# Both halves of the heads in whole float32: v and ones as 64-column operands, two heads' outputs in the row halves of one bank

## What was changed

The list `WHOLE_STEPS` now names both halves of v, so every apply takes whole float32 probabilities and v. The apply's operands change shape: v (64 columns) and a constant tile of ones (64 columns) are separate stationary operands. Head 0 of the pair writes rows 0 to 63 and head 1 rows 64 to 127 of the same bank: columns 0 to 255 of the bank take the sums by v, columns 256 to 511 the softmax sums. A pair is then eight float32 matmuls of 64 columns, head 0 and head 1 in turn. VectorE reads the sums for its first transpose from PSUM itself, and one multiply over 128 rows takes the place of two over 64. From the order lists these steps are gone: ScalarE's eight "probs" and sixteen "den", VectorE's four "v" and one "probs", GpSimd's seven "probs"; TensorE's list is as before. The memset of the ones inside v becomes one of two 128 x 64 tiles.

```diff
-WHOLE_STEPS = [("v", 0)]
+WHOLE_STEPS = [("v", 0), ("v", 1)]
...
@@ -155,11 +152,13 @@
 
         qT = pair_of("qT", [128, NG, 2, T])
         kT = pair_of("kT", [128, NG, 2, M])
-
-        v = [sb(f"v_{half}", [128, JC, H // 2, 2, DH], F32 if ("v", half) in WHOLE else F32R) for half in range(2)]
+        v = [sb(f"v_{half}", [128, JC, H // 2, DH], F32 if ("v", half) in WHOLE else F32R) for half in range(2)]
         v_rest = sb("v_rest", [128, JC, H, DH], F32R)
         o_raw = sb("o_raw", [128, 4, T])
+
+        ones = {F32: sb("ones", [128, DH]), F32R: sb("ones_r", [128, DH], F32R)}
         den_T = sb("den_T", [128, T])
+        inverse = sb("inverse", [128, T])
         den_inv = sb("den_inv", [128, T // 32])
         oT = pair_of("oT", [128, NP, T])
 
@@ -193,7 +192,7 @@
 
         q_hi, k_hi, v_hi = event("q_hi", NG), event("k_hi", NG), event("v_hi", 4)
         xT_hi, x2T_hi = event("xT_hi", 1), event("x2T_hi", 1)
-        probs_hi, exp_done, den_copied = event("probs_hi", NP), event("exp_done", NP), event("den_copied", NP)
+        probs_hi, exp_done = event("probs_hi", NP), event("exp_done", NP)
         o_hi, downT_ready, inter_hi = event("o_hi", NU), event("downT_ready", 1), event("inter_hi", 4)
 
         q_lo, k_lo, v_lo = event("q_lo", NG), event("k_lo", NG), event("v_lo", 4)
@@ -376,9 +375,8 @@
                     pool.wait_ge(pool_const, 5)
                     pool.memset(as_f32(down_s[:, :, 3 * ER:3 * ER + 2]), 1.0)
                     pool.memset(as_f32(down_s[:, :, 3 * ER + 2:128]), 0.0)
-                    for half in range(2):
-                        last = pool.memset(v[half][:, :, :, 1, :] if whole_v(half) else as_f32(v[half][:, :, :, 1, :]), 1.0)
-                    last.then_inc(ones_set, 1)
+                    pool.memset(ones[F32][:, :], 1.0)
+                    pool.memset(as_f32(ones[F32R][:, :]), 1.0).then_inc(ones_set, 1)
                 elif what == "ctx":
                     pool.wait_ge(ctx_hi[b], 1)
                     wait_whole_keys(pool, b)
@@ -442,9 +440,7 @@
                     half, j = divmod(k, 2)
                     wait(act, v_mm, b, k)
                     wait(act, pv_mm, b - 1, 4 * half + 3)
-                    if b == 0 and k == 0:
-                        act.wait_ge(ones_set, 1)
-                    evac(v[half][:, j, :, 0, :], src.rearrange("p (h d) -> p h d", d=DH), v_hi)
+                    evac(v[half][:, j, :, :], src.rearrange("p (h d) -> p h d", d=DH), v_hi)
                 elif what == "probs":
 
                     wait(act, clipped, b, k)
@@ -456,14 +452,6 @@
                     wait(act, pv_mm, b, k - 2)
                     act.activation(exp_s[:, k % 2, :, :, :], s_ps[k % 2][:, :, :, :], ACT.Exp, scale=SCALE) \
                         .then_inc(exp_done, 1)
-                elif what == "den":
-
-                    wait(act, pv_mm, b, k)
-                    if b * NU + k // 2 >= 2:
-                        wait_o_lo(act, *divmod(b * NU + k // 2 - 2, NU))
-                    for h in range(2):
-                        last = act.activation(o_raw[64 * h:64 * h + 64, k % 4, :], o_ps[k % 2][64:128, h, :], ACT.Copy)
-                    last.then_inc(den_copied, 1)
                 elif what == "o":
                     wait(act, o_normed, b, 2 * k + 1)
                     wait(act, wo_mm, b - 1, IT - 1)
@@ -582,31 +570,41 @@
                     half = k // 4
                     wait_v(pe, b, 1 + 2 * half)
                     wait(pe, o_normed, b, k - 2)
-                    heads = [v[half][:, :, 2 * (k % 4) + h, :, :].rearrange("p j a d -> p j (a d)") for h in range(2)]
+                    if b == 0 and k == 0:
+                        pe.wait_ge(ones_set, 1)
+
+                    o_rows = [o_ps[k % 2][64 * h:64 * h + 64, 0, :] for h in range(2)]
+                    den_rows = [o_ps[k % 2][64 * h:64 * h + 64, 1, :] for h in range(2)]
+                    steps = [(j, h, 2 * (k % 4) + h) for j in range(JC) for h in range(2)]
                     if whole_v(half):
                         wait(pe, exp_done, b, k)
-                        for h in range(2):
-                            for j in range(JC):
-                                last = pe.matmul(o_ps[k % 2][:, h, :], heads[h][:, j, :], exp_s[:, k % 2, h, j, :],
-                                                 start=j == 0, stop=j == JC - 1)
+                        for j, h, head in steps:
+                            pe.matmul(o_rows[h], v[half][:, j, head, :], exp_s[:, k % 2, h, j, :],
+                                      start=j == 0, stop=False, skip_group_check=True)
+                        for j, h, head in steps:
+                            last = pe.matmul(den_rows[h], ones[F32][:, :], exp_s[:, k % 2, h, j, :],
+                                             start=False, stop=j == JC - 1, skip_group_check=True)
                         last.then_inc(pv_mm, 1)
                         continue
                     pe.wait_ge(probs_hi, SCALAR_PROBS.index((b, k)) + 1)
                     for part in range(2):
-                        for h in range(2):
-                            for j in range(JC):
-                                pe.matmul(o_ps[k % 2][0:DH if part else 2 * DH, h, :],
-                                          v_rest[:, j, 2 * k + h, :] if part else heads[h][:, j, :],
-                                          probs[0][:, k % 2, h, j, :], start=part + h + j == 0, stop=False,
-                                          skip_group_check=True)
+                        for j, h, head in steps:
+                            pe.matmul(o_rows[h], v_rest[:, j, 2 * k + h, :] if part else v[half][:, j, head, :],
+                                      probs[0][:, k % 2, h, j, :], start=part + j == 0, stop=False,
+                                      skip_group_check=True)
+                    for j, h, head in steps:
+                        pe.matmul(den_rows[h], ones[F32R][:, :], probs[0][:, k % 2, h, j, :],
+                                  start=False, stop=False, skip_group_check=True)
                     if (b, k) in VECTOR_PROBS:
                         pe.wait_ge(vector_lo, VECTOR_PROBS.index((b, k)) + 1)
                     else:
                         pe.wait_ge(gpsimd_lo, GPSIMD_PROBS.index((b, k)) + 1)
-                    for h in range(2):
-                        for j in range(JC):
-                            last = pe.matmul(o_ps[k % 2][:, h, :], heads[h][:, j, :], probs[1][:, k % 2, h, j, :],
-                                             start=False, stop=j == JC - 1, skip_group_check=True)
+                    for j, h, head in steps:
+                        pe.matmul(den_rows[h], ones[F32R][:, :], probs[1][:, k % 2, h, j, :],
+                                  start=False, stop=j == JC - 1, skip_group_check=True)
+                    for j, h, head in steps:
+                        last = pe.matmul(o_rows[h], v[half][:, j, head, :], probs[1][:, k % 2, h, j, :],
+                                         start=False, stop=j == JC - 1, skip_group_check=True)
                     last.then_inc(pv_mm, 1)
                 elif what in ("wo", "wo_end"):
 
@@ -788,20 +786,18 @@
                     sub(probs[1][:, k % 2, :, :, :], exp_s[:, k % 2, :, :, :], probs[0][:, k % 2, :, :, :], vector_lo)
                 elif what == "norm":
 
-                    slot = k % 4
-                    wait(dve, den_copied, b, k)
-                    dve.transpose(den_T[:, :], o_raw[:, slot, :]).then_inc(den_turned, 1)
+                    wait(dve, pv_mm, b, k)
+                    dve.transpose(den_T[:, :], o_ps[k % 2][:, 1, :]).then_inc(den_turned, 1)
                     wait(dve, den_turned, b, k)
                     dve.reciprocal(den_inv[:, :], den_T[:, 0:T:32]).then_inc(inverted, 1)
                     wait(dve, inverted, b, k)
-                    dve.transpose(o_raw[:, slot, :].rearrange("p (a b) -> p a b", b=32),
+                    dve.transpose(inverse[:, :].rearrange("p (a b) -> p a b", b=32),
                                   den_inv[:, :, None].to_broadcast([128, T // 32, 32])).then_inc(inv_spread, 1)
                     wait(dve, inv_spread, b, k)
-                    for h in range(2):
-                        rows = slice(64 * h, 64 * h + 64)
-                        last = dve.tensor_tensor(o_raw[rows, slot, :], o_ps[k % 2][0:64, h, :], o_raw[rows, slot, :],
-                                                 ALU.mult)
-                    last.then_inc(o_normed, 1)
+                    if b * NU + k // 2 >= 2:
+                        wait_o_lo(dve, *divmod(b * NU + k // 2 - 2, NU))
+                    dve.tensor_tensor(o_raw[:, k % 4, :], o_ps[k % 2][:, 0, :], inverse[:, :], ALU.mult) \
+                        .then_inc(o_normed, 1)
                 elif what == "o":
                     wait(dve, o_hi, b, k)
                     slot = 2 * (k % 2)
@@ -825,7 +821,7 @@
                     half, j = divmod(k, 2)
```

(2 more changed lines are left out.)

## What the kernel has to compute

```python
q, k, v = heads(layernorm(x) @ Wq), *heads(split(ctx @ Wkv))
sim  = clip(where(mask, q @ k.T * 64**-0.5, -max), -5, 5)
out  = softmax(sim) @ v                                  # per head
x    = x + tanh(g_xattn) * (out @ Wo + bo)
h    = layernorm(x)
top1 = argmax(h @ gate_W.T + gate_b)                     # one of 8 experts
inter = relu(h @ wi_W.T + wi_b + lora_B[top1] @ (lora_A[top1] @ h))
x    = x + tanh(g_ffn) * (inter @ wo_W.T + wo_b)
```

## The kernel as it stood

| | us |
|---|---|
| time, median of 3 runs | 131.59 (130.65 to 131.94) |
| the profiled execution's own time | 131.4 |
| its span on the slowest core (cores: 127.8 to 129.1) | 129.1 |
| TensorE busy (PE), in the span | 122.6 (95%) |
| TensorE weight loads (PEld) | 113.8 (88%) |
| VectorE busy (DVE) | 90.7 (70%) |
| ScalarE busy (ACT) | 76.4 (59%) |
| GpSimd busy (POOL) | 64.5 (50%) |

### Profiler output for the unedited kernel

One profiled execution on the slowest core, in us unless ns is written; L12 is line 12 of the kernel. 1 busy time (PEld: TensorE's weight loads), 2 busy tenths in 40 slices (PEclk: granted clock), 3 DMA queues, 4 the chain that ended last, 5 costly groups with the idle time before them and its releaser, 6 DMA issues.

```text
span 129.1 us, 2560 instructions; the slowest of 8 cores (127.8 to 129.1 us)
## 1 busy us (share of the span) xinstructions
PE 122.6 (95%) x966; PEld 113.8 (88%) x966; DVE 90.7 (70%) x192; ACT 76.4 (59%) x124; POOL 64.5 (50%) x63
## 2 busy tenths in 40 slices
PE   5976999999999999999999999999999999999991
PEld 5974997789989989999889998999899999999991
DVE  0335885269979959789999689899998985270711
ACT  3143758836878988859866656997797101103400
POOL 4230099870730699992169306799963706000000
PEclk9999999999999999999999999999999999999999
DMA  3989998800000000000003900000000000110011
GB/s 90 208 239 345 347 331 220 252 24 0 5 3 0 3 5 0 0 0 0 5 0 94 364 11 5 0 0 0 0 5 0 0 0 8 41 41 0 0 41 41
DMA packets 3883, 8.80 MB, mean 68 GB/s; under 512 B 560, under 2 KB 1072, under 8 KB 3872
## 3 DMA queue, kind: packets, MB, share of 16 engines
q1 hardware_dynamic: 3872, 8.65, 21.8%
HBM read 8.13 MB, written 0.52 MB: 67 GB/s over the span
## 4 chain that ended last, share of the span: by engine, by line
PE 69%; DVE 9%; DMA 7%; POOL 6%; ACT 4%; issue 2%; SPq 2%; DVEq 0%; ACTq 0%
PE o_ps L590 8%; DMA wk_in<-in_Wk 7%; PE s_ps L577 6%; PE g_ps L682 6%; PE o_ps L598 4%; PE g_ps L524 4%; POOL wv_lo L373 4%; PE g_ps L537 4%; PE g_ps L532 4%; PE s_ps L658 3%; PE g_ps L686 3%; PE g_ps L658 3%; DVE s_ps L783 3%; PE g_ps L554 2%; PE o_ps L608 2%; PE g_ps L547 2%
## 5 line engine op out<-in xcount | busy, mean ns | idle before, releaser
L783 DVE SCALAR_TENSOR_TENSOR s_ps<-s_ps,bound 128x1024 f32<-128x1024 f32 x16 | 19.4, 1227 | 4.7 <-PE s_ps L577 4.6
L390 POOL TENSOR_TENSOR probs_lo_part<-exp_s,probs_hi_part 128x1024 fp32r<-128x1024 f32 x7 | 16.9, 2415 | 5.5 <-ACT exp_s L457 5.5
L457 ACT ACTIVATE exp_s<-s_ps 128x1024 f32<-128x1024 f32 x16 | 16.4, 1023 | 0.1
L590 PE MATMUL o_ps<-exp_s,v 128*128 128x256 f32 x64 | 15.3, 382 | 0.0
L465 ACT ACTIVATE o_raw<-o_ps 64x256 f32<-64x256 f32 x32 | 12.2, 381 | 5.2 <-PE o_ps L590 3.8
L802 DVE TENSOR_TENSOR o_raw<-o_ps,o_raw 64x256 f32<-64x256 f32 x32 | 13.3, 417 | 0.8
L590 PEld LDWEIGHTS o_ps<-exp_s,v 128*128 128x128 f32 x64 | 11.7, 189 | 1.7
L395 POOL TENSOR_TENSOR oT_lo<-o_raw,oT_hi 128x512 fp32r<-128x512 f32 x7 | 9.0, 1293 | 5.9 <-ACT oT_hi L415 5.9
L452 ACT ACTIVATE probs_hi_part<-s_ps 128x1024 fp32r<-128x1024 f32 x8 | 8.2, 1026 | 2.0 <-DVE s_ps L783 1.9
L373 POOL TENSOR_TENSOR wv_lo<-wv_in,wv_hi 128x1024 fp32r<-128x1024 f32 x2 | 4.8, 2418 | 7.7 <-ACT wv_hi L415 7.7
L694 DVE TENSOR_TENSOR kT_lo<-g_ps,kT_hi 128x512 fp32r<-128x512 f32 x8 | 5.5, 690 | 3.5 <-ACT kT_hi L415 3.4
(11 more groups left out here) (141 smaller groups left out, 349.7 us busy)
## 6 DMA issues: line engine op xcount, KB each, us to landing
wq_in<-in_Wq SPq DMA_DIRECT2D x4, 256.0 KB, 9.5
wk_in<-in_Wk SPq DMA_DIRECT2D x4, 256.0 KB, 9.1
wv_in<-in_Wv SPq DMA_DIRECT2D x2, 512.0 KB, 9.9
wi_in<-in_wi SPq DMA_DIRECT2D x2, 512.0 KB, 9.3
wf_in<-in_wf SPq DMA_DIRECT2D x2, 512.0 KB, 10.3
wo_in<-in_Wo SPq DMA_DIRECT2D x2, 512.0 KB, 14.1
c_in<-in_ctxT SPq DMA_DIRECT2D x2, 257.0 KB, 9.7
x_s<-in_x SPq DMA_DIRECT2D x2, 256.0 KB, 6.4
```

What stands on the lines that cost most here:

```text
L390: pool.tensor_tensor(probs[1][:, k % 2, :, :, :], exp_s[:, k % 2, :, :, :], as_f32(probs[0][:, k % 2, :, :, :]), ALU.subtract).then_inc(gp ...
L457: act.activation(exp_s[:, k % 2, :, :, :], s_ps[k % 2][:, :, :, :], ACT.Exp, scale=SCALE) \
L590: last = pe.matmul(o_ps[k % 2][:, h, :], heads[h][:, j, :], exp_s[:, k % 2, h, j, :], start=j == 0, stop=j == JC - 1)
L783: dve.scalar_tensor_tensor(s, s, -LIMIT, limit.to_broadcast([128, 2 * JC, T]), ALU.max, ALU.min).then_inc(clipped, 1)
```

## A guess before measuring

The prediction took TensorE's own work to bound the kernel after the start. Its terms, 131.6 + 2.6 + 4.0 - 0.5, summed to 137.7 us; it predicted 137.5 us, range 133 to 142.

## On the chip

Slower: a run takes 4.2% more time than it did.

The kernel after takes 137.34 us (median of 4 runs, 136.38 to 139.39); the kernel before, in the same sets of runs, 131.76 us. The ratio is 1.042 (95% interval 1.033 to 1.051): slower, by some 5.6 us. The core medians of the two profiled executions are 128.3 and 134.3 us.

The account below looks back on a forecast made before the run.

Parts of the forecast that it names:

- A microsecond added to TensorE is a microsecond of the kernel; what the others lose buys nothing.: From the span's fourth slice on: TensorE's own work sets the time; freed work elsewhere buys only TensorE's waits, one listed, 0.2 us.
- If the column halves run side by side, eight matmuls of 64 columns cost what four of 128 did.: In each apply: eight 64-column float32 matmuls of a pair cost 1.73 us, so pairs already whole float32 lose nothing.
- the 161 us predicted for that case: Column halves not side by side: each pair takes 3.46 us, adding some 30 us to the kernel; chance 0.13.
- 2.6 us for eight split pairs that become whole.: In the split half's applies: eight pairs go from 1.41 to 1.73 us, each losing 0.32 us, 2.6 us in all.
- 0.25 us for entering and leaving, 16 times, 4.0 us.: At each of 16 pairs on TensorE: entering and leaving the column-halves mode costs 0.25 us, 4 us in all.
- 0.5 us back at the start.: At the kernel's start: the long memset of ones goes, which gives back 0.5 us.

## Looking back

### Why the prediction was right

The kernel became 5.6 us slower (137.34 us; 137.5 was predicted, range 133 to 142), and the main cause is TensorE's own work: its applies went from 25.1 to 30.0 us, on an engine that was busy nearly without a break from the first of them to the end.

- **"A microsecond added to TensorE is a microsecond of the kernel; what the others lose buys nothing."** Right, but for 0.7 us (below). VectorE, ScalarE and GpSimd lost 10, 20 and 18 us of busy time, and the kernel gained next to nothing by it: with the whole float32 form alone, which frees the second exponential and the subtractions for half the heads, it was 1.1% slower, and with the new layout alone, for the heads that were whole float32 already, which drops their copies and half of their multiplies, 1.1% slower too.
- **"If the column halves run side by side, eight matmuls of 64 columns cost what four of 128 did."** Right, and the large stake of the prediction. With both heads of a pair writing the same 64 rows, and so on one column half, an apply took 3.60 us instead of 1.88 and the kernel 163.7 us, close to the 161 us predicted for that case. The Trainium skill, "TensorEngine Tiling (Array Packing)", section "Key Properties", says that different tiles load weights and multiply in parallel; the factor here is 3.60 / 1.88 = 1.91.
- **"2.6 us for eight split pairs that become whole."** Oversized: 1.9 us. This step took TensorE as busy without a break and a split pair at its bare 1.41 us. With that part of the change alone the stretch from the first apply to TensorE's last group grew by 1.9 us. The other 0.7 us had been TensorE's waiting time before, and the longer product filled it: 0.07 us in one split apply (0.53 us for its last group instead of 0.47), 0.10 in the scores behind another, and 0.50 behind a third, where TensorE was held up by the chain on VectorE (0.19 us of it listed as a wait) and by a small group after it (0.43 us instead of 0.24).
- **"0.25 us for entering and leaving, 16 times, 4.0 us."** Right in sum, and partly by luck: the 0.25 was a rough mean, and it met the mix of two prices, 0.34 us (0.14 in, 0.20 out) between full-array work, nine times, and 0.14 beside the scores, which have a mode of their own to enter or leave, seven times: 4.0 us. With one more switch in each apply, made by a small full-width matmul between its two groups, 0.38 us was added each, the small matmul included, and 144.6 us measured. The Trainium skill, "TensorEngine Tiling (Array Packing)", section "Key Properties", says that changing the tiling mode drains TensorE; the runs agree in that each change costs time.
- **"0.5 us back at the start."** Missed: the first apply began at 24.0 us before and at 24.2 us after (medians over the cores). The long memset of ones was on the chain of waits, but the wait of TensorE behind it was 0.2 us, and was there on four of the eight cores only. It is gone on all of them after. The cores differ by more than that in their other waits of the start (for the first weights 0 to 0.7 us before, 0 to 1.3 after), so a gain of this size does not show.

So 1.9 + 4.0 = 5.9 us, against 5.8 in the traces. The two misses, 0.7 us too much cost and 0.5 us of gain that did not come, nearly cancelled; that the forecast came within 0.2 us of the time is in part luck.

The kernel after rests on one more belief, which the prediction does not use and which was wrong: that the order head 0, head 1 in turn is what lets the halves overlap. Issued head by head, an apply took 1.93 us instead of 1.88.

Not tried: the split form itself in the column halves, which would tell whether the layout can pay where its product is cheaper.

### What to carry to other kernels

When one engine is busy without a break, price a change by that engine's passes alone, and count work freed elsewhere as zero unless a wait ends on it. Look for the small waits too, also as groups that take longer than their like: a longer product first fills them (0.7 us of 2.6 here). Before a narrow operand is used, ask what runs on the other half of the array at that time: 64 columns cost as much as 128 when alone. A change of the array's mode costs 0.14 to 0.34 us by its neighbours, so short groups in such a mode should do best next to each other, or next to work that changes the mode anyway. The runs show the second (0.14 us beside the scores); the first was not tried.

### What the runs showed of the hardware that was not expected

- The column halves don't need their matmuls issued in turn. With four records of one head issued ahead of four of the other, eight took 1.02 us against 1.01, and with both heads on the same half 1.87. So, inferred from these times (the trace does not say which half a record is on), the second half starts while earlier issued matmuls of the first still wait. The Trainium skill, "TensorE: Matmul & The Clock Gate", "Part 3: Packing small matmuls — row/col tiling", describes the starts of matmuls as strictly first in, first out; that does not agree with these two runs together, and here the measurement decides.
- The second group of eight in an apply lost a little by that order: 0.91 us instead of 0.86.
- The time to enter the mode is paid even where only one half is used: 1.87 against 1.73 us, with both heads on one half. Not every matmul of 64 columns pays it. In the split form of the kernel before, four float32r records of 64 columns follow four of 128, and the eight take 0.94 us, 0.118 each, with 0.47 for the four behind them. Why float32 differs here is not shown.
- A transpose of 128 x 256 on VectorE takes as long from PSUM (443 ns) as it took from SBUF (439 ns), and a multiply over 128 rows as long (424 ns) as one over 64 (417 ns).
